# Cross-attention and quantised FFN: two mixing tiles to other PSUM banks, and six weight pieces rounded later

**Profile.** The page is one execution under the profiler, slowest core; times in us unless marked ns, Lnnn a source line. Parts: engine busy times, 40 slices in busy tenths (PEclk is TensorE's granted clock), DMA queues, the critical chain, the costliest instruction groups (busy, mean ns, idle before and its releaser), DMA issues.

```text
span 359.2 us, 4262 instructions
## 1 busy us (share of the span) xinstructions
PE 350.7 (98%) x1421; PEld 190.1 (53%) x1421; DVE 214.4 (60%) x335; ACT 162.2 (45%) x252; POOL 109.1 (30%) x85
## 2 busy tenths in 40 slices
PE   8999999999799999999999999999999999999994
PEld 4454545444345555555555555555555555555553
DVE  0599799899988656445555736653453453223235
ACT  2576482764634642423467436445723323322230
POOL 0030203010000100205069735714983039970003
PEclk9999999999999999999999999999999999999999
DMA  7996561523700002200000130000013002510003
GB/s 240 427 411 239 206 221 27 221 58 89 261 0 3 0 0 68 49 0 0 0 0 0 32 87 1 0 1 1 0 43 74 2 0 88 200 63 0 0 2 117
DMA packets 17006, 29.01 MB, mean 81 GB/s; under 512 B 2017, under 2 KB 10465, under 8 KB 15969
## 3 DMA queue, kind: packets, MB, share of 16 engines
q1 hardware_dynamic: 16848, 28.59, 23.1%
q10 hardware_dynamic: 144, 0.26, 0.2%
HBM read 20.46 MB, written 4.19 MB: 69 GB/s over the span
## 4 chain that ended last, share of the span: by engine, by line
PE 88%; DVE 9%; issue 2%; POOL 0%; ACT 0%; DVEq 0%; POOLq 0%
PE bank L805 22%; PE bank L806 22%; PE bank L814 12%; PE bank L815 12%; PE bank L762 9%; PE bank L733 4%; PE bank L743 4%; DVE raw L384 2%; PE bank L750 1%; DVE x_all L417 1%; DVE magic L377 1%; PE bank L768 1%; DVE attnT L572 1%; DVE hT_lo L430 1%; DVE ctxT L424 1%
## 5 line engine op out<-in xcount | busy, mean ns | idle before, releaser
L508 DVE SCALAR_TENSOR_TENSOR attn<-bank,scales,attn 128x512 f32<-128x512 f32 x48 | 36.0, 749 | 90.5 <-PE bank L806 82.7
L814 PE MATMUL bank<-down_q,f_hi 128*128 (+1 forms) x188 | 83.0, 441 | 0.3 <-DVE f_lo L513 0.3
L815 PE MATMUL bank<-down_q,f_lo 128*128 (+1 forms) x188 | 74.3, 395 | 0.0
L805 PE MATMUL bank<-hT_hi,gate_q 128*128 128x512 f16 x192 | 73.2, 381 | 0.0
L806 PE MATMUL bank<-hT_lo,gate_q 128*128 128x512 f16 x192 | 72.8, 379 | 0.0
L805 PE MATMUL bank<-hT_hi,up_q 128*128 128x512 f16 x192 | 72.8, 379 | 0.0
L806 PE MATMUL bank<-hT_lo,up_q 128*128 128x512 f16 x192 | 72.8, 379 | 0.0
L698 ACT ACTIVATE f_hi<-attn 128x512 fp32r<-128x512 f32 x47 | 29.7, 632 | 87.4 <-DVE attn L508 87.4
L513 DVE TENSOR_TENSOR f_lo<-attn,f_hi 128x512 fp32r<-128x512 f32 x47 | 43.3, 922 | 30.7 <-ACT f_hi L698 30.7
L762 PE MATMUL bank<-attnT,xT 128*128 128x512 f32 x128 | 56.7, 593 | 1.9 <-DVE x_all L417 1.9
L695 ACT ACTIVATE attn<-bank,scales 128x512 f32<-128x512 f32 x48 | 32.8, 684 | 53.3 <-PE bank L806 53.1
(11 more groups left out here) (69 smaller groups left out, 339.2 us busy)
## 6 DMA issues: line engine op xcount, KB each, us to landing
raw<-in_w_all SPq DMA_DIRECT2D x18, 512.0 KB, 6.1
x_all<-in_x_rows SPq DMA_DIRECT2D x4, 1024.0 KB, 11.5
xT<-in_x_cols SPq DMA_DIRECT2D x4, 1024.0 KB, 8.0
ctxT<-ctxT SPq DMA_DIRECT2D x64, 64.0 KB, 2.0
out_x<-x_all SPq DMA_DIRECT2D x12, 256.0 KB, 2.0
ctxT<-in_ctx_cols SPq DMA_DIRECT2D x7, 256.0 KB, 7.1
out_x<-attnT SPq DMA_DIRECT2D x4, 256.0 KB, 2.0
ctxT<-in_ctx_cols ACTq DMA_DIRECT2D x1, 256.0 KB, 3.7
```

What stands on the lines that cost most here:

```text
L508: nc.vector.scalar_tensor_tensor(fused[:, q, :], gu_bank[q][1][:], col(scales, j * 2 + (IT + q)), silu[:, q, :], ALU.mult, ALU.mult).then_ ...
L805: mm(dst[:], lhsT, hT_hi[:, (b % 2) * KT + k, :], start=(k == 0), stop=False)
L814: mm(acc_bank[l][:], hi[:, l * P:(l + 1) * P], rhs, start=start, stop=False)
L815: t = mm(acc_bank[l][:], lo[:, l * P:(l + 1) * P], rhs, start=False, stop=stop)
```

**Timings so far.**

| what | before |
|---|---|
| median of three runs | 361.07 us (360.54 to 361.18) |
| the profiled execution's own time | 361.01 us |
| its span | 359.2 us |
| PE (TensorE) busy | 350.7 us (98%) |
| DVE (VectorE) busy | 214.4 us (60%) |
| ACT (ScalarE) busy | 162.2 us (45%) |
| POOL (GpSimd) busy | 109.1 us (30%) |
| chain that ended last | PE 88%, DVE 9%, issue 2% |
| mean silu (L695), fusion (L508), f_hi (L698), f_lo (L513) | 684, 749, 632, 922 ns |
| one subtraction of the magic numbers (L389) | 1.22 us |

**Task.**

```python
# x (4, 512, 512), ctx (4, 512, 256); weights in float8 e4m3, I = 1536
query = ctx @ Wq.T + bq;  key = ctx @ Wk.T + bk
attention = softmax(query @ key.T)                 # per batch, 512 x 512
x = x + layernorm(x) @ attention.T
h = layernorm(x)
gate = silu((h @ fp8(gate_w)) * gate_scale)
x = x + ((gate * ((h @ fp8(up_w)) * up_scale)) @ fp8(down_w)) * down_scale
```

**Change tried.** The third and fourth mixing tiles of the last batch go to banks 6 and 7 and wait for the projections' copies in place of the tiles before. The wait for all rows of x moves from the first down projection to the second gate and up projection, which writes those banks. On VectorE pieces 11 to 13 are finished in the first FFN batch, and pieces 14 to 17 take other places there.

```diff
-        m_bank, c_bank = bank[2:4], bank[6:8]
+        c_bank = bank[6:8]
+        mix_bank = [[bank[2], bank[3], bank[2], bank[3]]] * (NB - 1) + [[bank[2], bank[3], bank[6], bank[7]]]
...
             x1_rows(last - 1, 3)
             round_weights(8)
-            round_weights(9)
             magic_numbers(11)
             x1_rows(last, 0)
+            round_weights(9)
+            magic_numbers(12)
             round_weights(10)
-            magic_numbers(12)
-            round_weights(11)
             x1_rows(last, 1)
             magic_numbers(13)
             for k in range(KT):
                 copy_hT_lo(0, k)
...
-            round_weights(12)
             x1_rows(last, 2)
-            magic_numbers(14)
+            add_magic(11)
             x1_rows(last, 3)
-            add_magic(13)
...
-            add_beside = {1: 14, 3: 15, 5: 16, 7: 17}
-            subtract_beside = {0: 13, 2: 14, 4: 15, 7: 16, 8: 17}
-            magic_beside = {0: 15, 3: 16, 5: 17}
+            def weights_beside(n):
+                if n == 0:
+                    subtract_magic(11)
+                    magic_numbers(14)
+                    add_magic(12)
+                elif n == 1:
+                    subtract_magic(12)
+                    magic_numbers(15)
+                elif n == 2:
+                    add_magic(13)
+                elif n == 3:
+                    subtract_magic(13)
+                    magic_numbers(16)
+                elif n == 4:
+                    round_weights(14)
+                    magic_numbers(17)
+                elif n == 5:
+                    round_weights(15)
+                elif n == 7:
+                    round_weights(16)
+                elif n == 8:
+                    round_weights(17)
...
                     gate_silu(b, n, last_hi if b == NB - 1 and n == IT - 1 else None)
-                    if b == 0 and n in (0, 1, 3, 6):
-                        shift_weights({0: 14, 1: 15, 3: 16, 6: 17}[n])
+                    if b == 0 and n in (0, 1, 3, 4):
+                        shift_weights({0: 14, 1: 15, 3: 16, 4: 17}[n])
...
             def mix(b, l):
...
-                if b * LT + l >= 2:
+                if b * LT + l >= 2 and not (b == NB - 1 and l >= 2):
                     pe.wait_ge(x1_done, b * LT + l - 1)
+                if b == NB - 1 and l >= 2:
+                    pe.wait_ge(qk_done, 2 * NB - 2 + l - 1)
...
                     gate_up(0, 0, 0, None)
+                    pe.wait_ge(x1_done, NB * LT)
                     gate_up(0, 0, 1, None)
-                    pe.wait_ge(x1_done, NB * LT)
                 down(b, 0, 0)
```

More of the change, by code:

```diff
@@ L416, in x1_rows @@
                 xr = x_all[:, b * LT + l, :]
-                nc.vector.scalar_tensor_tensor(xr, m_bank[l % 2][:], ln_scale[:, b, l:l + 1], xr,
+                nc.vector.scalar_tensor_tensor(xr, mix_bank[b][l][:], ln_scale[:, b, l:l + 1], xr,
                                                ALU.mult, ALU.add).then_inc(x1_done, 1)
@@ L547, in _ @@
                     if b == 0:
[L548 to L553, removed]
+                        weights_beside(n)
                     if b < last:
@@ L761, in mix @@
                         pe.wait_ge(attnT_done, b * NT + (k + 1))
-                    t = mm(m_bank[l % 2][:], xT[:, (b % 2) * KT + k, l * P:(l + 1) * P], attnT[:, k, :],
+                    t = mm(mix_bank[b][l][:], xT[:, (b % 2) * KT + k, l * P:(l + 1) * P], attnT[:, k, :],
                            start=(k == 0), stop=(k == KT - 1))
@@ L767, in _ @@
             for _ in range(WARM_UP):
-                nc.tensor.transpose(m_bank[1][:, 0:P], ident[:], ident[:])
+                nc.tensor.transpose(bank[3][:, 0:P], ident[:], ident[:])
             project(0, 0)
```

**Forecast.** TensorE, busy 98% of the span, was taken to bound the kernel. Entering the FFN loop about 2.3 us earlier, then stalling about 2.7 us, gave a net 0.3 us loss: 361.3 us, between 359.7 and 362.2.

**Outcome.** The kernel now needs 0.66% more time.

The changed kernel takes 363.44 us (361.95 to 363.7, six runs) against 360.97 us for the kernel before in the same comparison: a ratio of 1.0066, 95% interval 1.005 to 1.0081. It is slower by two thirds of a per cent. The forecast was 361.3 us, between 359.7 and 362.2.

A forecast was written before the change was run, and what follows sets the result against it.

The forecast's parts named there:

- The two waits at the seam: TensorE's stalls around the change, 1.86 and 0.32 us, both forecast to go, so it enters the FFN loop about 2.3 us earlier.
- the first wait: Last mixing tile waits 1.86 us for VectorE to release its bank; the free banks were to remove this.
- the second: First down projection waits 0.32 us for f_lo; to go because pieces 11 to 13 leave VectorE ahead of the first fusions.
- The chain of VectorE and ScalarE at steps 4 and 5: First FFN batch: 9.1 us from 123.1 to 132.2 us, against 129.5 wanted and 131.85 before.
- A stall of 2.7 us: TensorE's forecast stall at the FFN down projection: gives back the 2.3 us earlier entry and 0.3 us more.
- just in time: First FFN batch: f_lo of step 4 was forecast at about 123.1 us, where it was before, without delaying TensorE.
- The strongest way to the other side: First FFN batch: silu of step 5 early, most of 2.3 us stays, about 359.0 us; chance 0.23 for faster by over 0.2%.

**Why the prediction was wrong.**

The changed kernel is slower because ScalarE's shift of weight piece 17 was moved to step 4 of the first FFN batch. There it waits for VectorE to round piece 14 and write the magic numbers of piece 17, and the silu of step 5 stands behind it. TensorE then pauses for 2.80 us, which lowers its clock to half for about 3 us. With that one shift put back behind step 6 the kernel took 358.7 us, 0.9938 of the kernel before in place of 1.0066. Point by point:

- *The two waits at the seam (the passage from attention to the FFN) go, and TensorE enters the FFN loop about 2.3 us earlier.* Right, a little short: both waits (1.86 and 0.32 us) are gone, and the loop runs 2.7 us earlier.
- *The free banks take away the first wait, the moved pieces the second.* The outcome came, the reason holds only in part. With the pieces moved and the banks as before, the bank's wait was already down to 0.15 us, and the time was 363.28 us (1.008), much like that of the whole change. With the banks alone the wait only moved: TensorE waited 2.32 us one projection later for the rows of x, and the kernel was slower, 1.0048. VectorE's order was what held TensorE, and the moved pieces cleared it.
- *The chain of VectorE and ScalarE at steps 4 and 5 ends at 132.2 us against 131.85 before, a stall of about 2.7 us.* Right in mechanism and nearly in size: 132.49 us, a pause of 2.80. One part was called "just in time" and was not: f_lo of step 4 came 0.30 us late, which cost 0.54 us in starts.
- *A stall of 2.7 us gives the gain back and 0.3 us more.* This step failed. It took a stall to cost its own length and had no term for the clock. Behind the pause the granted clock was 0.50, and matmuls started 0.43 us apart in place of 0.22; by the trace this cost 1.60 us more. With the pause filled by 12 matmuls, and the down projection just as late, the clock stayed at 1.00 and the time was 361.49 us (1.0021). The trace's sum is -2.70 + 0.54 + 3.07 + 1.60 = +2.5 us, where the forecast had +0.3. Without the clock it is +0.91, still 0.56 more than the forecast (132.2 - 131.85 = 0.35). Of this, 0.29 is the later end of the chain. The other 0.27 comes from the reading of 131.85: that is a time of the chain of waits, 0.30 us ahead of the second matmul by f_hi in that down projection (132.15), by which this sum counts; behind the pause the two are 0.57 us apart (132.49 and 133.06).
- *The strongest way to the other side: if the chain through steps 0 to 4 is shorter than forecast, the silu of step 5 comes early, and the time is about 359.0 us.* Its condition did not hold: f_lo of step 4 came at 123.27 us, forecast 123.1. But its price was good. The kernel with the shift put back has the silu of step 5 early in another way, 5.1 us earlier than in the changed kernel, and took 358.7 us.

The profile before gave no warning on the clock: its row of granted clocks reads 90% or more in all 40 slices, and behind its longest pause inside the dense work, 1.86 us, the clock stayed at 1.00. The new pause was longer, and what it would do to the clock was not priced.

**What to carry to other kernels.**

An instruction on an engine off the critical path is priced by what it waits for and by what stands behind it in that engine's order: one shift of 1.06 us, put where its input was four VectorE instructions away, held a silu by 5.1 us. When a chain forecasts that a busy TensorE will pause for more than it did before, add a term for the clock: give the time with and without it. And when a change has two parts, a run of each part alone tells which carries the gain; here the part with the visible purpose, the banks, carried little: with the pieces moved, 0.42 us at the entry of the FFN, and no difference of time clear of noise.

**What the runs showed of the hardware.**

In three kernels the clock fell behind a pause inside dense TensorE work, and the changed kernel with its pause filled kept it. Pauses of 2.32, 2.78 and 2.80 us (the banks alone, the moved pieces alone, the whole change) were followed by a granted clock of 0.50 for some 3 us, with the matmuls 0.43 us apart. In the one trace of the kernel before, a pause of 1.86 us was followed by 1.00. The fall did not come at once each time: behind the 2.80 us pause three matmuls still ran at 0.39 to 0.50 us, behind the 2.32 us pause the clock was still near 1.00 for 1.3 us, and behind the 2.78 us pause the first matmul already took 0.79 us. These are four cases and give no limit between them. The case of 1.86 us is one trace only: two of 15 other runs of the kernel before had a mean clock of 0.992, as low as the kernel with the banks alone, and took 361.09 and 361.61 us against 359.94 to 361.20 for the rest. They left no trace, so where their clock fell is open.
